# Last batch of an attention and feed-forward kernel: row tiles spread over all pairs of steps, fifteen steps in the running sum, other transfer slots

### Which function is being tuned?

```python
# x [4, 1024, 512], ctx [4, 2048, 512], 16 heads of 32, all float32
def attention(Q, K, V, mask, W_q, W_k, W_v, W_o):
    q, k, v = (heads(a @ w.T) for a, w in ((Q, W_q), (K, W_k), (V, W_v)))
    scores = einsum('bhqd,bhkd->bhqk', q, k) / sqrt(32)
    p = exp(clip(scores, -50, 50)) * mask
    out = einsum('bhqk,bhkd->bhqd', p / sum(p), v)
    return merge(out) @ W_o.T
def ffn(lhs, rhs):          # int8 with a scale for each row and each column
    q_lhs, q_rhs = round(lhs / lhs_scale), round(rhs / rhs_scale)
    return (q_lhs @ q_rhs) * lhs_scale * rhs_scale
x = x + attention(layernorm(x), ctx, ctx, mask, W_q, W_k, W_v, W_o)
x = x + ffn(layernorm(x), rhs)
```

### What does the change do?

Row tiles of the last batch are counted over all 64 pairs of its steps, and each of the twelve has its own pair for each event, in a table; the order in which the users take bank 6 follows from that table. VectorE's row work is put in another order within a pair: quantisation ahead of the first addition, and residual, scaling and the added row behind it. The running sum takes fifteen steps of a half, not fourteen, in the last batch, and all sixteen in the segment ahead of it; the matmuls for the denominators come behind the weighted sums. The high and low parts of the attention's output go into the key weights' buffers, no longer in use, instead of `denoms` and `sums`. The loads of `o_parts`, of 2 MB in one slot before, are cut and given slots of their own, and some loads of keys and queries move by a step. In the first batch of stage B each visit has one piece.

```diff
@@ -70,7 +70,11 @@
     20: [("K", 1, 3)], 21: [("V", 1, 0, 1), ("T", 1)],
     22: [("X", 1)], 23: [("V", 1, 0, 2)],
 }
-FIRST_BATCH = {**BOTH, 4: [("K", 0, 3)], 6: [], 7: [("V", 0, 0, 0)], 12: [], 13: [("load_x", 1), ("V", 0, 1, 2), ("split", 1)], 14: [("X", 0)]}
+FIRST_BATCH = {
+    **BOTH, 0: [("load_x", 0), ("K", 0, 0)], 1: [], 2: [("K", 0, 1)], 4: [("K", 0, 2)], 5: [("load_raw", 1), ("apply", 0)], 6: [("K", 0, 3)], 7: [],
+    8: [("V", 0, 0, 0)], 9: [("V", 0, 0, 1)], 10: [("V", 0, 0, 2)], 11: [("V", 0, 1, 0)],
+    12: [("V", 0, 1, 1)], 13: [("load_x", 1), ("V", 0, 1, 2), ("split", 1)], 14: [("X", 0)],
...
@@ -130,11 +134,32 @@
-DIRECT = (14, 15)
+DIRECT = (15,)
 D_BANK = 6
-ROW_TILES = 3
-PAIRS = {"O": (1, 3, 10), "norm": (2, 4, 11), "quant": (3, 5, 12), "whole": (4, 6, 13), "T": (5, 7, 14), "F": (6, 9, 15)}
+ROW_TILES = 12
+ROW_EVENTS = ("O", "norm", "quant", "whole", "T", "F", "add")
+ROW_PAIRS = (
+    (2, 2, 4, 5, 6, 7, 8), (5, 5, 7, 8, 9, 11, 12), (12, 12, 15, 16, 19, 20, 20), (16, 16, 18, 20, 22, 25, 25),
+    (23, 23, 25, 25, 26, 27, 28), (28, 28, 30, 32, 33, 35, 35), (31, 31, 33, 38, 39, 40, 40), (38, 38, 41, 42, 43, 44, 44),
+    (45, 45, 46, 47, 49, 50, 51), (47, 48, 49, 50, 51, 53, 54), (55, 55, 57, 57, 58, 59, 60), (57, 57, 58, 59, 61, 62, 62),
+)
+ROWS_AT = {event: {row[e]: n for n, row in enumerate(ROW_PAIRS)} for e, event in enumerate(ROW_EVENTS)}
+
+
+def order_of_the_bank():
+
+    users = []
+    for pair in range(G * KT):
+        users += [(event, ROWS_AT[event][pair]) for event in "OTF" if pair in ROWS_AT[event]]
+        if pair % (KT // 2) == 0:
+            users.append(("denoms", pair // (KT // 2)))
+    users.append(("denoms", 2 * G))
+    return dict(zip(users[1:], users))
+
+
+D_BEFORE = order_of_the_bank()
+ROW_LOADS = {0: 0, 1: 5, 2: 5, 3: 5, 4: 1, 5: 1, 6: 7, 7: 7, 8: 2, 9: 2, 10: 6, 11: 6}
...
@@ -150,7 +175,7 @@
         plan = {} if not a else {**(BOTH if c else FIRST_BATCH), **(ENDING_LAST if part == G - 1 else ENDING)} if b else alone(s)
         self.plan = {slot: [p for p in events if self.keeps(p)] for slot, events in plan.items()}
-        self.direct = DIRECT if self.final or self.last_a else ()
+        self.direct = DIRECT if self.final else ()
         self.added = [kt for kt in range(KT) if kt not in self.direct]
         self.adds = len(self.added) - 1
...
@@ -365,7 +390,11 @@
         inv_scale = sb("inv_scale", [P, 1])
         denoms = sb("denoms", [P, QB])
         sums = sb("sums", [P, QB])
-        o_hi = denoms[:, :].bitcast(F32R)
+
+        def o_split(seg, k):
+
+            return (w_hi["k"][:, k, :], w_lo["k"][:, k, :]) if seg.final else (denoms[:, :].bitcast(F32R), sums[:, :])
+
         den_c = sb("den_c", [P, G * QB // P])
         recip_c = sb("recip_c", [P, G * QB // P])
...
@@ -724,7 +751,7 @@
                 for first, k, on in ((0, 0, seg.prev and seg.b), (KT, 1, seg.b)):
                     if not on:
                         continue
-                    if slot == first + 2:
+                    if slot == first + (1 if seg.final else 2):
                         ct.wait_alone(sp, "denoms_copied", k)
                         sp.dma_start(den_c[:, :], denoms[0:P:DH, :]).then_inc(sems["denoms_spread"], 16)
...
@@ -748,45 +776,48 @@
                     half, step = divmod(slot, KT)
                     i = 2 * c + half
                     j, (j_next, qb_next) = (B - 1) * G + i % G, ((B - 1) * G + (i + 1) % G, (i + 1) // G)
-                    if step == 2:
+                    if step == (5 if slot > KT and c == 2 else 2):
                         if i == 0:
                             all_parts_stored(ct, "v_stored")
                         ct.wait_alone(sp, "scores_full", 2 * KT * half)
                         load_k(sp, j, 3)
+                    if slot == 28 and c == 0:
+                        ct.wait_alone(sp, "o_stored", 0)
+                        ct.wait_alone(sp, "tile_full", 0)
+                        load_o_rows(sp, 1, slice(0, G), slice(0, 2 * P), "rows_loaded1")
...
+                    if slot == 12 and c == 1:
+                        load_o_rows(sp, 1, slice(0, G), slice(2 * P, QB), "rows_loaded7")
+                    if slot == 18 and c == 2:
+                        ct.wait_alone(sp, "o_stored", 0)
+                        sp.wait_ge(fs["o_full"], 4)
+                        load_o_rows(sp, 2, slice(0, G), slice(0, 2 * P), "rows_loaded2")
+                    if slot == 28 and c == 2:
+                        load_o_rows(sp, 2, slice(0, G), slice(2 * P, QB), "rows_loaded6")
+                    if slot == 22 and c == 3:
+                        ct.wait_alone(sp, "o_stored", 0)
+                        sp.wait_ge(fs["o_full"], 8)
+                        load_o_rows(sp, 3, slice(0, 2), slice(0, QB), "rows_loaded3")
+                    if slot == 31 and c == 3:
+                        ct.wait_alone(sp, "o_stored", 32)
+                        load_o_rows(sp, 3, slice(2, 3), slice(0, QB), "rows_loaded4")
                     if step == 3:
                         ct.wait_alone(sp, "step_summed", KT * half)
                         load_v(j, 3)
                     if i + 1 < 2 * G:
-                        if step == 1:
-                            ct.wait_alone(sp, "scores_full", 2 * KT * half)
+                        if step == 8:
                             load_q(sp, j_next, qb_next, (i + 1) % 2)
                         for quarter in range(3):
-                            if step == 4 * quarter + 5:
+                            if step == 4 * quarter + 6 - (quarter == 2):
                                 ct.wait_alone(sp, "scores_full", 2 * (KT * half + 4 * quarter + 4))
                                 load_k(sp, j_next, quarter)
                             if step == 4 * quarter + 7 - (quarter == 2):
                                 ct.wait_alone(sp, "step_summed", KT * half + 4 * quarter + 4)
                                 load_v(j_next, quarter)
-                    if slot == 16 and c != 1:
-                        ct.wait_alone(sp, "o_stored", 0)
-                        if c == 0:
-                            ct.wait_alone(sp, "tile_full", 0)
-                            load_o_rows(sp, 1, slice(0, G), slice(0, QB), "rows_loaded1")
-                        if c == 2:
-                            sp.wait_ge(fs["o_full"], 4)
-                            load_o_rows(sp, 2, slice(0, G), slice(0, P), "rows_loaded2")
-                            load_o_rows(sp, 2, slice(0, G), slice(P, QB), "rows_loaded6")
-                        if c == 3:
-                            sp.wait_ge(fs["o_full"], 8)
-                            load_o_rows(sp, 3, slice(0, 2), slice(0, QB), "rows_loaded3")
-                    if slot == 31 and c == 3:
-                        ct.wait_alone(sp, "o_stored", 32)
-                        load_o_rows(sp, 3, slice(2, 3), slice(0, QB), "rows_loaded4")
-                    for at, stored, loaded in ((1, -1, 1), (15, 0, 2), (21, 1, 3)):
-                        if slot == at and (c or at > 1):
-                            store_rows(sp, ROW_TILES * c + stored)
-                            if ROW_TILES * c + loaded < FULL:
-                                load_x_rows(sp, ROW_TILES * c + loaded)
+                    for n in range(FULL - 1):
+                        if STEPS * c + slot == 2 * ROW_PAIRS[n][-1] + 2:
+                            store_rows(sp, n)
+                            if n + 2 < FULL:
+                                load_x_rows(sp, n + 2)
             def first_rows(seg, ct):
...
@@ -963,26 +994,33 @@
                 def denoms_of(n):
                     half = 2 * (n // STEPS) + n % STEPS // KT
-                    direct = seg.direct if n >= 0 else seg.before.direct
+                    direct = [m for m in (n, n + 1) if m % KT in (seg if n >= 0 else seg.before).direct]
                     ct.wait(pe, "add_done", seg.adds * (half + 1))
                     ct.wait(pe, "denoms_copied", half)
-                    if seg.a or seg.final and seg.part == 0 and n < 0:
+                    if seg.a:
                         freed(last_d[0])
-                    elif n < 0:
-                        pe.wait_ge(fs["y_scaled"], ROW_TILES * seg.part)
                     else:
-                        pe.wait_ge(fs["qT_copied"], ROW_TILES * seg.part + 2)
+                        bank_free(("denoms", 2 * seg.part + (n >= 0)))
                     for h in range(G):
                         last = nc.tensor.matmul(dsum[DH * h:DH * h + DH, :], ones[:, :], acc[:, h, :], start=True, stop=not direct)
                     last.then_inc(sems["acc_summed" if direct else "denoms_full"], 1)
-                    if not direct:
-                        return
-                    for m in (n, n + 1):
+                    for m in direct:
                         ct.wait(pe, "exp_done", 2 * m + 2)
                         ct.wait(pe, "probs_ready", 2 * m + 2)
```

(116 more changed lines are left out.)

1 line of the change is left out of this document (added).

### What does the profiler show before the change?

The page is one execution under the profiler, slowest core; times in us unless marked ns, Lnnn a source line. Parts: engine busy times, 40 slices in busy tenths (PEclk is TensorE's granted clock), DMA queues, the critical chain, the costliest instruction groups (busy, mean ns, idle before and its releaser), DMA issues.

```text
span 1773.4 us, 29878 instructions
## 1 busy us (share of the span) xinstructions
PE 1693.4 (95%) x10456; PEld 1005.5 (57%) x10456; DVE 1464.8 (83%) x1692; ACT 1313.7 (74%) x1729; POOL 143.1 (8%) x76
## 2 busy tenths in 40 slices
PE   7999999999999999999999999999999988988987
PEld 7895665656565666656565666656565433343433
DVE  5647888888889989898997989899886777788776
ACT  4557887878787878878787877878776767776774
POOL 0000000000001111110101111010100001010101
PEclk9999999999999999999999999999999999999998
DMA  7786655556665665667567576757557886769732
GB/s 261 219 243 147 169 146 148 144 142 161 156 168 145 167 178 136 187 159 205 126 163 175 139 187 154 204 127 188 155 154 192 206 198 146 172 146 215 173 96 77
DMA packets 233283, 295.90 MB, mean 167 GB/s; under 512 B 28200, under 2 KB 138792, under 8 KB 232616
## 3 DMA queue, kind: packets, MB, share of 16 engines
q1 hardware_dynamic: 230968, 289.21, 63.8%
q10 hardware_dynamic: 2160, 4.72, 1.0%
HBM read 201.59 MB, written 92.00 MB: 166 GB/s over the span
## 4 chain that ended last, share of the span: by engine, by line
PE 74%; DVE 9%; issue 5%; ACT 5%; DMA 4%; SPq 2%; POOL 0%; POOLq 0%; DVEq 0%; ACTq 0%
PE tile L922 23%; PE wsum L959 21%; PE scores L944 20%; DVE acc L1487 5%; ACT probs L1189 4%; PE scores L922 2%; DMA v_parts<-v_stage 2%; PE scores L1082 2%; PE tile L976 1%; PE tile L984 1%; PE tile L1082 1%; PE tile L1045 1%; DMA row_lo<-o_parts 1%; PE tile L1022 1%; DMA den_c<-denoms 1%
## 5 line engine op out<-in xcount | busy, mean ns | idle before, releaser
L1189 ACT ACTIVATE probs<-scores 128x1024 f32<-128x1024 f32 x939 | 914.0, 1027 | 228.3 <-PE scores L944 170.1
L1487 DVE TENSOR_TENSOR acc<-acc,probs 128x2048 f32<-128x2048 f32 x428 | 978.1, 2285 | 81.6 <-ACT probs L1189 69.4
L959 PE MATMUL wsum<-probs,v_sb 128*32 128x512 f32 x4096 | 503.0, 609 | 0.0
L944 PE MATMUL scores<-q_stack,k_stack 128*128 128x512 f32 x1536 | 447.2, 410 | 12.5 <-ACT probs L1189 11.6
L944 PEld LDWEIGHTS scores<-q_stack,k_stack 128*128 128x128 f32 x1536 | 264.5, 188 | 228.3 <-ACT probs L1189 136.0
L959 PEld LDWEIGHTS wsum<-probs,v_sb 128*32 128x32 f32 x4096 | 109.0, 110 | 250.0 <-issue 232.9
L1578 POOL TENSOR_TENSOR rstd<-var_eps,minus_half 128x1 f32<-128x1 f32 x48 | 103.9, 2164 | 1202.5 <-DVE var_eps L1386 1202.5
L1487 DVE TENSOR_TENSOR acc<-probs 128x2048 f32<-128x2048 f32 x32 | 73.4, 2292 | 80.5 <-PE tile L976 44.3
L1082 PE MATMUL scores<-q_stack,k_stack 128*128 128x512 f32 x342 | 110.8, 426 | 19.4 <-ACT probs L1189 19.4
L922 PE MATMUL tile<-ctx_hi,wk_hi 128*128 128x256 f32 x412 | 116.5, 283 | 0.0
L922 PE MATMUL tile<-ctx_hi,wk_lo 128*128 128x256 f32 x412 | 116.0, 282 | 0.0
(11 more groups left out here) (236 smaller groups left out, 1996.8 us busy)
## 6 DMA issues: line engine op xcount, KB each, us to landing
k_stack<-k_parts SPq DMA_DIRECT2D x312, 256.0 KB, 7.4
q_stack<-q_parts SPq DMA_DIRECT2D x124, 256.0 KB, 7.0
v_sb<-v_parts SPq DMA_DIRECT2D x80, 256.0 KB, 7.3
v_parts<-v_stage SPq DMA_DIRECT2D x64, 256.0 KB, 5.3
raw<-ctxT SPq DMA_DIRECT2D x27, 512.0 KB, 6.2
k_parts<-stage_hi SPq DMA_DIRECT2D x96, 128.0 KB, 4.2
k_parts<-stage_lo SPq DMA_DIRECT2D x96, 128.0 KB, 2.2
x_in<-x SPq DMA_DIRECT2D x33, 256.0 KB, 3.6
```

The costliest lines, as they stand in the source:

```text
L944: last = nc.tensor.matmul(scores[:, h, :], k_stack[:, kt // 4, h, (kt % 4) * P:(kt % 4 + 1) * P], q_stack[:, qb, h, :], start=True, stop=True)
L959: last = nc.tensor.matmul(wsum[DH * h:DH * h + DH, :], v_sb[:, kt, DH * h:DH * h + DH], probs[:, n % RING, h, :], start=(kt == 0), stop=(k ...
L1189: nc.scalar.activation(probs[:, slot % RING, 2 * pair:2 * pair + 2, :], score_banks(seg, slot, pair), ACT.Exp, scale=1.0 / math.sqrt(DH)). ...
L1487: nc.vector.tensor_tensor(acc[:, :, :], other, probs[:, slot % RING, :, :], ALU.add).then_inc(sems["add_done"], 1)
```

### How long did it take before?

| | before |
|---|---|
| median of three runs | 1771.81 us (1766.87 to 1779.0) |
| profiled execution: time, span | 1775.31 us, 1773.4 us |
| TensorE busy | 1693.4 us, 95% |
| VectorE busy | 1464.8 us, 83% |
| ScalarE busy | 1313.7 us, 74% |
| TensorE share of the chain that ended last | 74% |
| VectorE share of that chain | 9% |

### What happened to the run time?

The edit saved 2.5% of the run time.

The changed kernel takes 1730.64 us (median of four runs, 1729.25 to 1732.81) against 1772.88 us for the kernel before beside it (1766.87 to 1779.0): a ratio of 0.9753, 95% interval 0.973 to 0.9776. It is 42 us faster.

What follows compares the result with a forecast made beforehand. In the last batch neither TensorE nor VectorE is full, as lumped row work makes holes. Gains of 16 (idle), 5 (clock), 5 (passes) and 1 us sum to 27; 24 off 1771.8 gives 1748 us, between 1728 and 1773.

Steps and rivals of the forecast that it cites:

- The lumps and the clock: Last batch: row work in neighbouring pairs fills VectorE, TensorE stands, then the clock falls to 0.57 and 0.68.
- the ring of four buffers: Last batch: the four probabilities buffers close when VectorE is full, leaving TensorE working 1.4 and 1.9 of 4 us.
- 43 us of idle time: TensorE's idle time in some 400 us of last batch; the prediction expected 16 us of it back.
- the removed passes: Twelve passes of probabilities through the ones matrix go, about 11 us of TensorE work; 5 us counted as gain.
- The clock's term: Last batch: 5 us gained through TensorE's granted clock, as fewer holes mean fewer falls behind them.
- the stated range: Kernel time between 1728 and 1773 us, around the predicted 1748 us.
- The fear for VectorE: Last batch: twelve more additions, 27 us, fit VectorE's slack of about 95 us but bring it close to TensorE's pace.
- the whole hole: All 43 us of TensorE's idle time in the last batch; only 16 us were expected back.
- its way to a slower kernel: Fifteenth addition and same-pair projection make VectorE the limit; eight halves each end 3 us later, 1796 us; slower by over 1%: 0.11.
- the first batch's plan: The changed plan of the first batch was given a gain of 1 us.
- The loss in waits on the shared bank: Part of the 27 us sum lost in waits on the one shared bank, so 24 us were taken off.

### Why was the prediction right in direction and range, and its gain too small?

**What made the kernel faster.** The prediction took 24 us off, to 1748 us, and the kernel takes 1730.64 us. The time is 42 us shorter, and the traces put 41.2 of the 46 us of their spans into the last batch, 389.1 us before and 347.9 us after. Of these, 19.4 us are idle time of TensorE and 21.8 us its busy time. The main cause is that VectorE's row work no longer comes in lumps. With only the twelve row tiles put back into their old pairs the kernel took 1755.6 us, 25 us more than as changed, and the last batch 374.5 us. Undoing parts one on top of the other gives this account of the last batch, each length from one profiled execution:

| kernel | last batch, us | step | TensorE idle | TensorE busy |
|---|---|---|---|---|
| as changed | 347.9 | | 21.3 | 326.6 |
| loads in their old slots, product of reciprocals a pair later | 357.6 | 9.7 | 27.9 | 329.7 |
| and row tiles in their old pairs | 371.8 | 14.2 | 39.4 | 332.4 |
| and fourteen steps in the sum, denominators ahead of the sums | 383.0 | 11.2 | 38.0 | 345.0 |
| before | 389.1 | 6.1 | 40.7 | 348.4 |

The steps hang on the order: with the new slots the pairs are worth 26.6 us and not 14.2, and with the pairs old the slots are worth nothing (374.5 against 371.8 us). The parts close the same holes, so no single share can be called that of a part. Slots and pairs act mostly on TensorE's idle time, the ends of the halves on its work. By time, old pairs alone, 0.9895 of before (0.987 to 0.992) against 0.9753 (0.973 to 0.9776), is clear of noise; the slots with the product (0.9796, 0.9758 to 0.9835) and the ends of the halves are not clear when undone alone.

**The lumps and the clock: the place right, the path in part another, the clock undersized.** The prediction said that row work in neighbouring pairs fills VectorE and closes the ring of four buffers, and that TensorE pays once by standing and once by a lower clock. In the kernel before TensorE worked 1.37 of 4 us from 1366 us, and the clock in the next 4 us was 0.57 of full, a mix of its two levels, 2.4 and 1.2 GHz. In stretches of 4 us counted from 1344 us on, TensorE works under 2.9 of 4 us at ten places of the last batch before, at two as changed (1372 and 1684 us), and at six with only the row tiles back in their old pairs; behind five of these six the clock fell, down to 0.53, and behind the one at 1384 us it did not. So most holes are paid twice, as the prediction said. Their path it had only in part. TensorE's waits for probabilities, where a closed ring shows, fell from 32.1 to 13.8 us in the last batch. With only the row tiles put back they rose to no more than 16.4 us, and the larger part of the new idle time was ahead of the transpositions of the row tiles, 12.5 us against 2.2: TensorE stood for rows that VectorE, full of additions and row work, had not finished. The Trainium skill, page "TensorE: Matmul & The Clock Gate", section "What's actually happening", has the throttled clock as the default that activity releases. The trace agrees: the falls to 0.57 before and to 0.53 with the old pairs each stand behind a stretch in which TensorE idled.

**The terms of the sum.** Of the 43 us of idle time the prediction wanted 16 back, and the traces show 19.4 (40.7 to 21.3 us). For the clock it set 5 us and for the removed passes 5 us. TensorE's busy time fell by 21.8 us: 9.4 us are in the group of passes through the ones matrix (16.7 to 7.3 us), and of the other 12.4 us the weighted sums have the most (133.7 to 122.5 us, a mean of 643 to 604 ns). The granted clock rose from 0.96 to 0.99, and 0.03 of 389 us is 12 us, an estimate that agrees. The clock's term, 5 us where some 12 were measured, is the largest miss; next come the passes, 5 us of 9.4, and the idle time, 16 of 19.4. The measured time lies 3 us above the lower bound of the stated range, so it is the width of the range that holds it.

**The fear for VectorE: it came close to TensorE's pace, without harm.** The prediction did not count on the whole hole, as twelve more additions of 2.29 us would bring VectorE close to TensorE's pace, and its way to a slower kernel, 1796 us, was the fifteenth addition together with a projection whose result VectorE takes in the same pair. VectorE is now 92% busy in the last batch, up from 77%, and TensorE 94%. Yet with that addition alone taken back, and its pass through the ones matrix with it, the kernel took 1734.0 us (0.9766 of before), no faster than as changed: VectorE had 15.7 us less work in the last batch, TensorE 10.7 us more. The additions fit into time in which VectorE had waited: its waits for probabilities were 64.9 us in the last batch before and 4.0 us after. With both changes at the ends of the halves put back, on top of old pairs and old slots, that wait was 59.9 us, against 21.5 us with the new ends plus 15.4 us for the denominators' matmuls. It cost TensorE no idle time, though (38.0 against 39.4 us). The 11.2 us of that step are TensorE's own work, 12.6 us more, of which the passes are 9.8 us (17.1 against 7.3).

**What the prediction had no term for: the slots of the transfers.** It costed the row tiles, the passes and the additions, and nothing for the new slots and the product of the reciprocals a pair earlier. With the old slots and the early product the kernel took 1765.7 us, 35 us more than as changed: the transfer of 8 KB that takes the reciprocals out to memory took 7.39 us right behind 2 MB of keys and queries, where one in the changed kernel took 2.60 us, and VectorE, which takes its work in order, stood 36.7 us for the reciprocals. With the product late again, the same slots cost only about 8 us (1739.02 us). So the early product needs the large loads to stand elsewhere. What it earns there isn't known, as the new slots with the late product were not run. The Trainium skill, page "DMA: Bandwidth & Descriptors", section "Queues, rings and completion order", says that each DMA engine consumes the descriptors of a ring in order. The trace agrees with that: the transfer of 7.39 us was issued on the same queue right behind the 2 MB, the one of 2.60 us over 4 us after the last large load.

**The two terms left.** For the first batch's plan the prediction set 1 us; the profiled execution is 2.5 us faster up to its end (527.7 and 525.2 us), of which TensorE's idle time accounts for 1.6 us (22.6 and 21.0 us). But in the other kernels, which have this plan too, the same place came at 524.1 to 526.9 us, so 2.5 us is no more than the spread. No run undid that plan alone. The loss in waits on the shared bank, 3 us of the prediction, isn't in sight: TensorE's waits for VectorE ahead of the row tiles' projections and transpositions in the last batch are 2.5 us together, and were 8.6 us before.

**What stays open.** About a third of the gain. With the pairs, the slots, the late product and both ends of the halves put back the kernel took 1762.7 us, where the kernel before took 1778.3 us beside it: 15.6 us of the 42 that no part undone here explains. In the traces 6.1 us of them are in the last batch and 7 us ahead of it. The 7 us may be no gain at all: of two kernels with the same code there, one reached its last batch at 1343.5 us and the other at 1351.5 us, as late as the kernel before. What no run put back are the other buffers for the attention's parts, the spread of the denominators a slot earlier, ScalarE's exponentials of the second step of a pair behind its row work, the slots in which rows are stored and loaded, and the first batch's plan. The order of VectorE's work inside a pair isn't among the gains: put back on top of the others, it gave 379.5 us where 383.0 us stood without, and 1759.55 us against 1762.7.

### What carries over to other kernels?

When two engines are both far from full in a stage, look at stretches of a few us rather than at shares: an engine with 23% of slack held TensorE up because its side work came in lumps. Ask of each lump both which buffers it keeps closed and which of its own results the other engine takes next. Spread the side work first; moving transfers earned nothing here until that was done. Price such a hole with the clock behind it. When a wait of an engine goes away, look at whether the bottleneck's idle time went with it. And when a consumer is moved earlier, check how long the small transfers that feed it stand behind large ones on their queue.

### What did the runs show of the hardware?

The reciprocals' way out to memory (8 KB) took 2.60 us in the changed kernel where its queue had had no large load for 4 us, and 7.39 us where 2 MB of loads had been issued just ahead of it. Over the eight halves of the last batch the queue waited 19.5 us for it with the new slots and 56.3 us with the old ones. The way back, which spreads the reciprocals over 256 KB, took 7.19 us with the old slots and 7.58 us with the new ones. TensorE's granted clock fell to 0.53 to 0.67 behind five of six holes of the kernel with the old pairs, and the weighted-sum matmuls of the last batch took a mean of 643 ns before and 604 ns as changed.
